# A fourth normalised x made before the first routing, and GpSimd's weight splits held until then

**Profile.** How to read it: one execution, slowest core, us unless ns; L and a number is a source line. 1 busy time by engine, 2 the same in 40 slices (tenths; PEclk the granted TensorE clock), 3 DMA queues, 4 the chain that set the end, 5 groups by cost and what they waited for, 6 DMA issues and landing times. The chain is left out here.

```text
span 597.1 us, 14096 instructions
## 1 busy us (share of the span) xinstructions
PE 573.4 (96%) x4404; PEld 484.6 (81%) x4404; DVE 490.3 (82%) x1150; ACT 351.9 (59%) x1136; POOL 285.9 (48%) x324
## 2 busy tenths in 40 slices
PE   6999999999999999999999999999889999999998
PEld 5868888888888888888888888887767777777786
DVE  6999977977977986987888798798768878877776
ACT  3438657557556656556665776765745455455652
POOL 3367754845663664674474658646951211211000
PEclk9999999999999999999999999999979999999999
DMA  8200201100200200200110000245101101101000
GB/s 280 72 0 4 88 1 36 54 2 0 88 0 0 88 0 0 88 0 0 35 52 0 19 3 1 89 120 204 32 16 52 54 26 50 54 26 51 2 10 20
DMA packets 17009, 25.64 MB, mean 43 GB/s; under 512 B 2880, under 2 KB 12608, under 8 KB 16832
## 3 DMA queue, kind: packets, MB, share of 16 engines
q1 hardware_dynamic: 16960, 25.03, 12.5%
HBM read 17.55 MB, written 1.05 MB: 31 GB/s over the span
## 5 line engine op out<-in xcount | busy, mean ns | idle before, releaser
L947 POOL TENSOR_TENSOR sa_qt<-sa_rope_cos,sa_rope_sin 128x512 f32<-128x512 f32 x32 | 41.2, 1288 | 43.4 <-DVE sa_rope_sin L798 42.7
L884 ACT ACTIVATE sa_v<-bank 128x256 f32<-128x256 f32 x64 | 24.4, 382 | 62.8 <-PE bank L268 62.7
L266 PE MATMUL bank<-ht_hi,sa_qk_hi 128*128 128x512 f32 x128 | 55.4, 433 | 1.2 <-DVE sa_gate L803 0.8
L857 ACT ACTIVATE sa_ex<-sa_okb,sa_minus_top 128x64 f32<-128x64 f32 x128 | 42.9, 340 | 22.5 <-DVE sa_minus_top L750 22.5
L947 POOL TENSOR_TENSOR sa_kt<-sa_rope_cos,sa_rope_sin 128x512 f32<-128x512 f32 x32 | 41.3, 1290 | 26.1 <-DVE sa_rope_sin L798 26.0
L266 PE MATMUL bank<-sa_vg_hi,ht_hi 128*128 128x512 f32 x128 | 52.8, 413 | 0.5 <-DVE sa_rope_sin L798 0.5
L268 PE MATMUL bank<-sa_vg_hi,ht_lo 128*128 128x512 f32 x128 | 50.5, 395 | 0.0
L267 PE MATMUL bank<-sa_vg_lo,ht_hi 128*128 128x512 f32 x128 | 50.5, 394 | 0.0
L268 PE MATMUL bank<-ht_hi,sa_qk_lo 128*128 128x512 f32 x128 | 50.4, 394 | 0.0
L267 PE MATMUL bank<-ht_lo,sa_qk_hi 128*128 128x512 f32 x128 | 50.2, 392 | 0.0
L796 DVE TENSOR_TENSOR sa_rope_cos<-bank,con 128x512 f32<-128x512 f32 x64 | 43.9, 686 | 6.5 <-PE bank L268 6.0
(11 more groups left out here) (208 smaller groups left out, 1807.6 us busy)
## 6 DMA issues: line engine op xcount, KB each, us to landing
sa_qk_raw<-in_wqk SPq DMA_DIRECT2D x8, 512.0 KB, 3.5
sa_vg_raw<-in_wvg SPq DMA_DIRECT2D x8, 512.0 KB, 3.2
sa_wo_raw<-in_wo SPq DMA_DIRECT2D x8, 256.0 KB, 2.8
xf_kt<-xf_rot_hi SPq DMA_DIRECT2D x16, 128.0 KB, 2.1
xf_qt<-xf_rot_hi SPq DMA_DIRECT2D x16, 128.0 KB, 2.1
xf_w_raw<-in_w SPq DMA_DIRECT2D x2, 640.0 KB, 6.7
xf_w_raw<-in_w SPq DMA_DIRECT2D x1, 1152.0 KB, 7.3
xs<-in_x SPq DMA_DIRECT2D x2, 512.0 KB, 4.5
```

Source lines behind the costliest of these rows:

```text
L266: pe.matmul(out, w_hi, m_hi, start=first, stop=False)
L857: ins = act.activation(ex[:, s, u, :], okb[:, s, u, :], ACT.Exp, bias=minus_top[:, s, u:u + 1], accum_out=total[:, buffer_of(i, g, 4), u:u ...
L947: pool.tensor_tensor(dst[:, h, c * HALF:(c + 1) * HALF], rope_cos[:, s, :], rope_sin[:, s, :], ALU.add).then_inc(roped, 1)
```

**Old kernel.**

| what | value |
|---|---|
| time, median of 3 runs | 599.27 us |
| the profiled execution's own time | 598.9 us |
| its span in the trace | 597.1 us |
| TensorE matmul busy (PE) | 573.4 us, 96% |
| VectorE busy (DVE) | 490.3 us, 82% |
| ScalarE busy (ACT) | 351.9 us, 59% |
| GpSimd busy (POOL) | 285.9 us, 48% |
| mean granted TensorE clock | 0.994 of full |

**Task.**

```python
x = x + slot_attention(layernorm(x))            # 16 heads of 128
x = x + cross_attention(layernorm(x), ctx)      # 32 heads of 8, rotary positions
x = x + ffn(layernorm(x))                       # a shared expert, and 2 of 8 routed ones

# ffn, xt: all tokens
scores = sigmoid(xt @ gate_w.T)
top_scores, sel = top_k(scores, 2)
# each chosen expert sees the token times its score
h = silu(routed_x @ w1[e].T) * (routed_x @ w3[e].T)
out = shared(xt) + sum_over_chosen(h @ w2[e].T)
```

**Patch.** H, the making of h2, moves from the head of a turn to the end of the turn before it, and the fourth sequence's H goes into the start table, between HN and HT of the first sequence. ROT part 0 moves in the same way on GpSimd. GpSimd's split of the fifth expert's weights (index 4, `RAW`) waits until four h2 have been made, and a new step HOLD waits for the first `routed`; the splits of the sixth to ninth expert, one LO and one BIAS come behind it. HN waits only for the splits whose raw weights it overwrites.

```diff
-X_DVE = [("H", 0), ("T", 0), ("G", 0), ...
+X_DVE = [("T", 0), ("G", 0), ...
...
-    ("T", 2), ("HN", 0), ..., ("R", 2), ("Y", 0)]
+    ("T", 2), ("HN", 0), ..., ("R", 2), ("Y", 0), ("H", 0)]
 X_DVE_START = ...
-    ("S3", 0, 0), ("L1", 7, 1), ("HN", 0, 0), ("HT", 0, 0), ("R", 0, 0), ("GT", 0, 0), ("R", 1, 0), ("R", 2, 0)]
+    ("S3", 0, 0), ("L1", 7, 1), ("HN", 0, 0), ("H", 0, 3), ("HT", 0, 0), ("R", 0, 0), ("GT", 0, 0), ("R", 1, 0), ("R", 2, 0)]
-X_POOL = [("ROT", 0), ("LO", 0), ("ROT", 1), ("BIAS", 0), ("S3", 0), ("LO", 1)]
+X_POOL = [("LO", 0), ("ROT", 1), ("BIAS", 0), ("S3", 0), ("LO", 1), ("ROT", 0)]
 X_POOL_START = ...
-    ... ("WL", 3, 3), ("S3", 0, 0), ("WL", 4, 4), ("WL", 5, 5),
-    ("LO", 1, 2), ("BIAS", 0, 2), ("WL", 6, 6), ("WL", 7, 7), ("WL", 8, 8), ("7N2", 3, 7)]
+    ... ("WL", 3, 3), ("S3", 0, 0), ("WL", 4, 4), ("HOLD", 0, 0), ("LO", 1, 2),
+    ("BIAS", 0, 2), ("WL", 5, 5), ("WL", 6, 6), ("ROT", 0, 3), ("WL", 7, 7), ("WL", 8, 8), ("7N2", 3, 7)]
 AHEAD = {...
-    "HT": 0, "GT": 0, "R": 0, "U": -1, "T": -1, "Y": -1, "ST": -1}
+    "HT": 0, "GT": 0, "R": 0, "U": -1, "T": -1, "Y": -1, "ST": -1, ("H", 0): 3, ("ROT", 0): 3}
 # steps_of
-        yield step, n, turn + AHEAD.get(step, 2)
+        b = turn + AHEAD.get((step, n), AHEAD.get(step, 2))
+        if b < SEQS:
+            yield step, n, b
 # VectorE, HN
-                    if b == 0:
-                        dve.wait_ge(w_lo_done, RAW)
+                    if b < RAW:
+                        dve.wait_ge(w_lo_done, b + 1)
 # GpSimd
+                elif step == "HOLD":
+                    pool.wait_ge(routed, done(b))
 ...
                     pool.wait_ge(w_hi_done, b + 1)
+                    if b == RAW:
+                        pool.wait_ge(h2_done, done(3))
                     pool.tensor_tensor(w13_lo[:, :, w13_of(b)], raw_of(b), ...)
```

More of the change, by code:

```diff
@@ L1068 @@
     ("Y", 3, 7), ("Y", 4, 7)]
-X_DVE = [("H", 0), ("T", 0), ("G", 0), ("U", 1), ("L1", 0), ("L1", 1), ("L1", 2), ("L1", 3), ("U", 2), ("DV", 0),
+X_DVE = [("T", 0), ("G", 0), ("U", 1), ("L1", 0), ("L1", 1), ("L1", 2), ("L1", 3), ("U", 2), ("DV", 0),
     ("T", 1), ("G", 3), ("L1", 4), ("L1", 5), ("DV", 1), ("L1", 6), ("L1", 7), ("U", 3), ("OUT", 0), ("S3", 0),
-    ("T", 2), ("HN", 0), ("U", 4), ("HT", 0), ("T", 3), ("T", 4), ("R", 0), ("GT", 0), ("R", 1), ("R", 2), ("Y", 0)]
+    ("T", 2), ("HN", 0), ("U", 4), ("HT", 0), ("T", 3), ("T", 4), ("R", 0), ("GT", 0), ("R", 1), ("R", 2), ("Y", 0), ("H", 0)]
 X_DVE_START = [("6A", 0, 6), ("6QK", 0, 6), ("6E", 0, 6), ("6A", 1, 6), ("6ST", 0, 6), ("6QK", 1, 6), ("6E", 1, 6),
```

**Outcome.** Change in run time: -1.1%.

The changed kernel takes 592.98 us (median of 4 runs, 592.68 to 593.03), beside 599.23 us for the kernel before on the same chip (median of 4, 598.96 to 600.33): the ratio is 0.9891, with a 95% interval of 0.9874 to 0.9908. The profiled executions show 593.01 and 598.9 us, and spans of 591.2 and 597.1 us. Up to 400 us of the span the busy times of both agree within 0.4 us on every engine, so the difference is made later.

What follows compares the result with a forecast made beforehand. The prediction took TensorE's waiting and slow clock in the first full turn as the limit the change removes: 5.4 + 0.9 - 0.5 = 5.8 us less, 593.5 us, 8 times in 10 between 592.3 and 596.9 us.

Steps and rivals of the forecast that it cites:

- the late place of h2: First full turn: VectorE reaches the fourth h2 only behind the whole first routing, so TensorE stands still for 1.93 us.
- making h2 earlier takes the cause away: Start table: the fourth h2, made right behind HN where VectorE waits for ScalarE anyway, is ready when TensorE needs it.
- The wait of 1.93 us: TensorE's idle time ahead of the transposes of the fourth h2, early in the first full turn.
- The first turn of the pipeline: Between starts of second-logit matmuls: 27.75 us beside 22.37 us later, 5.38 us too many, idle time and slow clock together.
- HN, taken as 0.9 us shorter: First HN on VectorE: with GpSimd silent it ends about 0.9 us earlier, and gate, routing and next first logits with it.
- The weight splits held back: GpSimd's four held splits, one LO and one BIAS: late splits may delay a rotary step by some tenths; 0.5 us off.
- The fallen clock: First turn: if TensorE's clock falls all the same, about 3.5 us stay lost, which gives 597.0 us.

**Why the prediction was right, and where its reason was not.**

The predicted 593.5 us is 0.5 us above the measured 592.98, and the way was forecast rightly. The place and the size were read rightly too. The cause that was named for the main part, the late place of h2, gives about half of the gain by itself and isn't needed for it; that the sum came out is in part luck, since the change brought along the hold of GpSimd, whose effect on the routing was in no term.

**The main cause.** GpSimd's bulk work (a bias addition and weight splits) ran beside the first routing and stretched three of its small VectorE instructions, so that it took 4.24 us in place of 2.57; the fourth h2 behind it took 1.42 us in place of 0.41. So everything that VectorE does for the next turn (this h2, and the rotary products, which free a bank of PSUM for TensorE's next matmuls) came late, TensorE stood still, and in most executions its clock fell. With GpSimd held silent during HN and the routing, and h2 left in its old place behind the routing, the kernel took 592.86 us, beside 599.02 before: the whole gain. With GpSimd held during the routing alone, it took 593.99 beside 599.30.

**The step that failed: that TensorE waits because h2 stands behind the whole routing, and that making h2 earlier takes the cause away.** With the early h2 alone the kernel took 595.51 us beside 599.02, a little over half of the gain, and TensorE waited 1.41 us for the bank behind h2. The wait of 1.93 us that the prediction went by was the first of two that end with the same late routing. In the change as it stands the early h2 isn't needed: without it, h2 is done 0.76 us before TensorE comes to it. The prediction had seen that h2 and HN took 1.4 us beside GpSimd in place of 0.4, but didn't carry the same reading to the routing between them, which lost 1.67 us, more than either.

**The first turn of the pipeline, taken as 5.4 us too long, all of it to be had.** This held: it fell from 27.75 to 22.56 us, 5.19 us less, and the later turns stayed at 22.36.

**HN, taken as 0.9 us shorter without GpSimd beside it.** This held: it fell from 1.34 to 0.41 us, and with HN put back beside a split (and h2 in its old place) the kernel took 593.99 in place of 593.15 us, 0.84 more. Between the profiles before and after, the next turn's first logits start only 0.59 us earlier, 429.28 beside 429.87, because HN itself began 0.32 us later in the execution after.

**The weight splits held back, for which 0.5 us were taken off.** Mis-sized: the first turn of the changed kernel is 0.2 us longer than its second, 22.56 beside 22.36, and the profile shows no wait of TensorE for a late split.

**The fallen clock, priced at 3.5 us.** Mis-sized: with the gap of the kernel before filled with transposes of a constant, so that nothing came earlier but the clock stayed up, the kernel took 596.50 us beside 599.02. So the clock was worth 2.5 us. The parts then add up: 2.6 us of clock (first turn 27.75 to 25.18 with the gap filled), 2.6 us of waiting (25.18 to 22.56), 0.8 to 0.9 us of HN, together about 6.1, beside 6.25 us measured and 5.9 us between the two profiled spans.

The Trainium skill's page "SBUF — State Buffer", section "SBUF: two separate sides", says that VectorE and GpSimd share one pair of ports, which a GpSimd instruction, or a VectorE instruction with two inputs in SBUF (against a GpSimd instruction that reads SBUF) or in a mode that uses two ports, holds for its whole length, so that the other blocks until the end. The traces here agree: with the splits let into the routing, a VectorE instruction of 64 elements a row with two SBUF inputs took 1.30 us in place of 0.21 and ended 0.08 us behind GpSimd's.

**What to carry to other kernels.**

A chain of small VectorE instructions on SBUF that another engine waits for was cheap here only while GpSimd was silent (2.57 us, beside 4.24 and 6.92); look at the durations of the same line in an early and a late turn, and hold bulk GpSimd work for the 2 to 3 us that the chain needs if its result isn't wanted soon. Where a trace names one wait behind a late stretch, look for the next one that ends with the same stretch before giving the gain to moving the first. Where TensorE's gap pulls its clock down, price idle time and clock apart, by filling the gap with idle work.

**What the runs showed that had not been expected.**

- A wait put in for quiet can move the stretch to another place and gain nothing: with the fifth split waiting for h2 but no hold, HN took 0.41 us, yet the kernel took 599.37 us beside 599.02 before, because the splits moved 0.9 us later and the routing began 0.9 us earlier, so that the pause of 1.00 us between splits, in which it had begun before, was lost to it. The routing grew from 4.24 to 6.92 us.
- The length of a stretched instruction followed the GpSimd instruction beside it and not its own size: in that kernel without the hold, 8 elements a row took 1.03 us, 64 took 1.30 us, beside 0.17 and 0.21 us in quiet. Not every instruction was stretched: in that routing VectorE's product that reads a bank of PSUM took 0.29 us beside a running GpSimd instruction and 0.29 us without, and a reduction of one SBUF tensor took 0.22 us both times.
- The same kernel meets the fall of the clock in some executions and not in others: the kernel before kept a clock of 0.997 or more in 6 of 25 runs, and took 596.4 to 597.3 us in those.
